# Two ScalarE copies put on VectorE, and a GpSimd addition put ahead of a scaling, in a four-step attention loop

## The chip, the cores and the metric

The kernel runs on one core of a Trainium2 chip. The metric is the device time of one execution in microseconds (us); smaller is better. The engines of the core run their own instruction streams and meet at semaphores: TensorE (PE in the profile, PEld for its weight loads), VectorE (DVE), ScalarE (ACT), GpSimd (POOL) and SyncE (SP), which here only issues transfers.

## What is computed

Eight sequences of 512 rows and 128 features go through a "macaron" block: a feed-forward stage, a linear-attention stage, and the same feed-forward stage again. Each feed-forward stage is itself a two-layer local-attention transformer (8 heads of 64, windows of 64 rows):

```python
x = x + 0.5 * ffn(layernorm(x))
x = x + attn(layernorm(x))
x = x + 0.5 * ffn(layernorm(x))

def _layer(x, wqkv, qs, ksc, wo, lg, lb, w1, b1, w2, b2):   # ffn = two of these
    q, k, v = split(shift_token(x) @ wqkv, 3)
    q = l2norm(q) * qs
    k = l2norm(k) * ksc
    q, k = rotary_xpos(q, k)
    x = x + local_attention(q, k, v) @ wo
    h = norm(shift_token(x)) * lg + lb
    a, g = split(h @ w1 + b1, 2)
    return x + (a * gelu(g)) @ w2 + b2
```

## The kernel before

A **unit** is one sequence in one layer, so a feed-forward stage has 16 units, and the kernel runs that stage twice (`f` is 0 and 1), with the linear-attention stage between. A unit is cut into four **steps** `s` = 0 to 3, one for each tile of 128 rows. The kernel is a software pipeline written out by hand: every engine runs the same function `body(f, i, U0, U1, U2)` with its own part of the work, and at unit `i`, step `s`, it does the projections and the rotation of tile `s` (U0), the scores and the softmax of the tile two steps back (`qs`), the second half of attention of the tile three steps back (`pw`), and pieces of the gated MLP of unit `i - 2` (U2). Units 0 and 1 are written out, units 2 to 9 are a loop, units 10 to 14 are a second loop, unit 15 is written out, and two draining rounds follow. The order on each engine is the order in the source; waits are on semaphores that count up.

The pieces that the change and the prediction touch, by their lines:

- VectorE, `turned(n)` (lines 1142 to 1153): multiplies k (`n` = 1) or q (`n` = 0) in PSUM by the cosine table into `t1` and by the sine table into `rot`. It comes for k near the start of a step and for q near its end.
- GpSimd, `add(n)` (line 1348): adds `t1` and `rot` of k or q. It signals `added[n]`.
- VectorE, lines 1189 and 1161: sums of squares of q and k in each step, and, in the second and last step, a small operation (`bounded_sums`) on the sums of two tiles. ScalarE takes logarithm and exponential (`roots`), VectorE's `inverse_norms` (lines 1166 to 1170) ends with `rn`.
- GpSimd, line 1357: the **scaling**, one multiplication of q and k of the tile one step back by `rn`. In the second and last step it must wait for the `rn` that VectorE writes near the end of that same step.
- TensorE, `turn(n)` (line 759): transposes the scaled k (into the bank `bT[1]`) and q (`bT[0]`) of the tile two steps back. ScalarE copies them to `kT` (line 1006) and `qT` (line 1009); the scores (line 832, behind the masks of line 823) wait for both.
- TensorE, line 889: the product with V into `bT[0]`; ScalarE copies it to `oT` (line 1055). `turn(0)` of the next step, which reuses the bank, and the product with `wo` (line 862) wait for that.
- The MLP's first product (`hidden`, lines 739 to 741) is strewn over the second and third step; VectorE's `gated(1)` (line 1132) is the first VectorE instruction of the third step, it waits for one of these products, and TensorE's `hidden(bM, 2)` waits for it.
- VectorE, line 1195: the maximum of the scores, for which ScalarE's exponentials wait.
- GpSimd, line 1375: divides the probabilities by their sums when VectorE's `rs` (line 1246, the last VectorE instruction of a step) is there.

Of the kernel before, what the change touches and what calls it, by code (L numbers as in the profile page):

```python
# [27 lines left out]
P = 128  # L28
SEQS, N, D = 8, 512, 128
TILES = N // P  # L30
DEPTH, HEADS, DH, WINDOW = 2, 8, 64, 64
INNER = HEADS * DH
PAIRS = HEADS // 2
# [84 lines left out]
def build(nc, t, out):  # L118
    with ExitStack() as ctx:  # L119
        def sb(name, shape, dt=F32):  # L120
            return ctx.enter_context(nc.sbuf_tensor(name, shape, dt))

        def sem(name):
            return ctx.enter_context(nc.semaphore(name))
# [6 lines left out]
        bT = [ps[:, 5, :], ps[:, 6, :]]  # L131
# [34 lines left out]
        kT = sb("kT", [P, PAIRS, WINDOW + N])  # L166
# [7 lines left out]
        oT = sb("oT", [P, PAIRS, P])  # L174
# [72 lines left out]
        qT_ready, kT_ready, qT_evac, kT_evac = sem("qT_ready"), sem("kT_ready"), sem("qT_evac"), sem("kT_evac")  # L247
# [4 lines left out]
        o_ready, oT_evac = sem("o_ready"), sem("oT_evac")  # L252
# [23 lines left out]
        def yt(u, n):  # L276

            return Y[:, bass.ds((u % YSLOTS) * TILES + n, 1), :].rearrange("p a d -> p (a d)")
# [681 lines left out]
        def _(act):  # L960
            def body(f, i, U0, U1, U2):
# [14 lines left out]
                for s in range(TILES):  # L976
                    gA, gS_, gP = g0 + s, g0 + s - 2, g0 + s - 3
                    qs, pw = (U0 if s >= 2 else U1), (U0 if s == 3 else U1)
                    ts = (s - 2) % TILES
# [22 lines left out]
                        act.wait_ge(q_ready, gA + 1)  # L1002
                        nc.scalar.activation(sq[:, 0:INNER], bQ, ACT.Square).then_inc(sq_done[0], 1)
                    if qs:
                        act.wait_ge(kT_ready, gS_ + 1)
                        nc.scalar.copy(kT[:, :, WINDOW + ts * P:WINDOW + (ts + 1) * P],
                                       bT[1].rearrange("p (b c) -> p b c", b=PAIRS)).then_inc(kT_evac, 1)
                        act.wait_ge(qT_ready, gS_ + 1)
                        nc.scalar.copy(qT[:, :, :], bT[0].rearrange("p (b c) -> p b c", b=PAIRS)).then_inc(qT_evac, 1)  # L1009
                    if s == 2 and U2 and drain < 0:  # L1010
# [39 lines left out]
                    if s == 1 and U2 and drain < 0:  # L1050
                        nc.scalar.preload_act_table_set("gelu_and_others")
                        gelu(1, bM, 2)
                    if pw:
                        act.wait_ge(o_ready, gP + 1)
                        nc.scalar.copy(oT[:, :, :], bT[0].rearrange("p (b c) -> p b c", b=PAIRS)).then_inc(oT_evac, 1)
                    if s == 1 and U2 and drain < 0:
# [61 lines left out]
        def _(dve):  # L1118
            def body(f, i, U0, U1, U2):
# [16 lines left out]
                for s in range(TILES):  # L1136
                    gA, gS_, gP = g0 + s, g0 + s - 2, g0 + s - 3
                    qs, pw = (U0 if s >= 2 else U1), (U0 if s == 3 else U1)
# [38 lines left out]
                    def projected():  # L1177

                        dve.wait_ge(wo_ready, gP)
                        nc.vector.tensor_tensor(yt(i - 1, s), bM[:, 0:D], yt(i - 1, s), ALU.add).then_inc(x1_done, 1)  # L1180

                    if s == 2 and U2 and drain < 0:
                        gated(1, bM, 3, 1)
                    if s == 3 and U2 and drain < 0:
# [58 lines left out]
                    if qs:  # L1243
                        dve.wait_ge(exp_done, 2 * gS_ + 2)
                        wait(dve, pn_done, 2 * gS_)
                        nc.vector.reciprocal(rs[:, :], sums[:, :]).then_inc(rs_ready, 1)  # L1246
                    if s < 2 and drain == 0:
                        residuals(dve, f, s, s + 1)
                    if isinstance(i, int) and i < 2:
# [86 lines left out]
        def _(pool):  # L1336
            def body(f, i, U0, U1, U2):
                unit = UNITS * f + i
                g0 = TILES * unit
                for s in range(TILES):  # L1340
                    gA, gS_ = g0 + s, g0 + s - 2
                    qs, sc = (U0 if s >= 2 else U1), (U0 if s >= 1 else U1)
                    ts, tn = (s - 2) % TILES, (s - 1) % TILES

                    def add(n):

                        pool.wait_ge(t_ready[n], 2 * gA + 2)
                        nc.gpsimd.tensor_tensor(rot[:, s, n, :], t1[:, n, :, :].rearrange("p h d -> p (h d)"), rot[:, s, n, :],  # L1348
                                                ALU.add).then_inc(added[n], 1)

                    if sc:

                        pool.wait_ge(norm_step, PAIR_OPS * (2 * unit + (0, 1, 1, 2)[s]))
                        for n in range(2):
                            pool.wait_ge(added[n], gA)
                        both = rot[:, tn, :, :].rearrange("p n (h d) -> p (n h) d", h=HEADS)
                        nc.gpsimd.tensor_tensor(both, both, rn[:, tn // 2, (tn % 2) * 2 * HEADS:(tn % 2 + 1) * 2 * HEADS]  # L1357
                                                .unsqueeze(2).to_broadcast([P, 2 * HEADS, DH]), ALU.mult).then_inc(rot_ready, 1)
                    if U0:
                        add(1)  # L1360
                    if s == 0 and U2:

                        pool.wait_ge(ln_step, norm_base(f, i - 2) + LN_BODY)
                        nc.gpsimd.tensor_tensor(var[:, :], mv[:, :, 1], epsilon[:, :], ALU.add).then_inc(rstd_ready, 1)  # L1364
                        nc.gpsimd.tensor_tensor(mean[:, :], mv[:, :, 0], minus_one[:, :], ALU.mult).then_inc(rstd_ready, 1)  # L1365
                        pool.wait_ge(rstd_ready, 4 * (unit - 2) + 2)
                        nc.gpsimd.tensor_tensor(rstd[:, :], var[:, :], minus_half[:, :], ALU.pow).then_inc(rstd_ready, 1)  # L1367
                        pool.wait_ge(rstd_ready, 4 * (unit - 2) + 3)
                        nc.gpsimd.tensor_tensor(shift[:, :], mean[:, :], rstd[:, :], ALU.mult).then_inc(rstd_ready, 1)  # L1369
                    if qs:  # L1370

                        pool.wait_ge(rs_ready, gS_ + 1)
                        for b in range(2):
                            p4 = pr[:, ts % 2, 4 * b:4 * b + 4, :]
                            nc.gpsimd.tensor_tensor(p4, p4, rs[:, 4 * b:4 * b + 4].unsqueeze(2).to_broadcast([P, 4, P]),  # L1375
                                                    ALU.mult).then_inc(pn_done, 1)
                    if U0:
                        add(0)
                    if s == 1 and U2:

                        pool.wait_ge(h2_in, SHIFTED * (unit - 1))
                        y = Y[:, bass.ds(((i - 2) % YSLOTS) * TILES, TILES), :]
                        bias = b2[:, bass.ds((i - 2) // SEQS, 1), :].rearrange("p a d -> p (a d)")
                        nc.gpsimd.tensor_tensor(y, y, bias.unsqueeze(1).to_broadcast([P, TILES, D]), ALU.add).then_inc(b2_added, 1)  # L1384
                    if s == 3 and U2:

                        pool.wait_ge(ff_evac, unit)
                        pool.wait_ge(b2_added, unit - 1)  # L1388
                        nc.gpsimd.tensor_tensor(Y4[:, slot(i - 2 + SEQS), :].rearrange("p a n -> p (a n)"), ff[:, :],
                                                Y4[:, slot(i - 2), :].rearrange("p a n -> p (a n)"), ALU.add).then_inc(y_final, 1)  # L1390
# [101 lines left out]
```

## Time and profile before

| | |
|---|---|
| time, median of 3 runs | 1555.14 us (1553.92 to 1557.78) |
| the profiled execution | 1556.52 us, of which its span is 1554.7 us |
| PE busy | 1376.0 us (89%) |
| PEld busy | 1124.0 us (72%) |
| ACT busy | 1158.7 us (75%) |
| DVE busy | 1105.5 us (71%) |
| POOL busy | 986.8 us (63%) |
| mean granted TensorE clock | 0.974 of full speed |

The span runs from the first to the last instruction. Busy shares are means over stages that differ: a filling pipeline, a steady loop and a drain, twice, and the linear-attention stage in the middle, from about 690 to 865 us. In a row of the timeline the columns are start, duration, engine, line, operation, and output<-input with sizes; a bracket at its end says how long the engine sat idle before it and what ended that.

### The profile page before, as it was taken

What the parts mean: (1) busy time and instruction counts of PE and PEld (TensorE: products, weight loads), DVE (VectorE), ACT (ScalarE), POOL (GpSimd) and SP (SyncE); (2) the same over time, 40 slices, a digit from 0 to 9 for tenths busy, and PEclk for the clock granted to TensorE, in tenths of its full rate; (3) what the DMA queues carried; (4) which work ended last, traced back from release to release, by engine and by line L of the source; (5) the groups of instructions that cost most, each with busy time, mean ns of one, the idle gap of its engine ahead of it and who ended that gap; (6) DMA issues with size and microseconds to landing.
All of it is one profiled execution on the core that took longest, in us unless ns stands there. A gap on an engine that the chain in (4) does not pass through costs nothing. (4 is left out here: it accounts for less than half of the span.)

```text
span 1554.7 us, 43007 instructions
## 1 busy us (share of the span) xinstructions
PE 1376.0 (89%) x15320; PEld 1124.0 (72%) x15320; DVE 1105.5 (71%) x2362; ACT 1158.7 (75%) x3590; POOL 986.8 (63%) x899
## 2 busy tenths in 40 slices
PE   3679999999999999985879779999999999999985
PEld 2558777777777777774857567777777777787774
DVE  6857777777777777766745567777777777777763
ACT  2588888888888888862445588888888888888872
POOL 2566777777777777752102467777777777777772
PEclk9799999999999999997999899999999999999998
DMA  5011111111111111100000111111111111111111
GB/s 209 21 32 29 37 34 37 37 37 37 37 38 38 37 37 37 31 18 5 1 1 1 31 32 39 38 37 37 36 31 37 37 38 38 37 37 37 31 22 61
DMA packets 89687, 56.39 MB, mean 36 GB/s; under 512 B 72720, under 2 KB 72848, under 8 KB 89488
## 3 DMA queue, kind: packets, MB, share of 16 engines
q1 hardware_dynamic: 88410, 55.16, 15.4%
q8 instruction: 43, 0.70, 0.2%
q10 hardware_dynamic: 1206, 0.29, 0.1%
q14 instruction: 28, 0.23, 0.1%
HBM read 7.21 MB, written 2.10 MB: 6 GB/s over the span
## 5 line engine op out<-in xcount | busy, mean ns | idle before, releaser
L1357 POOL TENSOR_TENSOR rot<-rot,rn 128x1024 f32<-128x1024 f32 x128 | 243.5, 1902 | 290.7 <-DVE rn L1170 284.0
L994 ACT ACTIVATE pr<-ps,nmax 128x128 f32<-128x128 f32 x1024 | 360.8, 378 | 14.5 <-DVE nmax L1195 14.5
L1348 POOL TENSOR_TENSOR rot<-t,rot 128x512 f32<-128x512 f32 x256 | 327.6, 1280 | 16.6 <-DVE rot L1151 16.6
L1375 POOL TENSOR_TENSOR pr<-pr,rs 128x512 f32<-128x512 f32 x256 | 261.6, 1043 | 63.9 <-DVE rs L1246 63.9
L1148 DVE TENSOR_TENSOR t<-ps,ropeL 128x512 f32<-128x512 f32 x256 | 175.3, 685 | 101.2 <-ACT sq L1001 86.4
L994 ACT ACTIVATION_READ_ACCUMULATOR pr<-ps,nmax 128x1 f32 x1024 | 223.6, 218 | 0.0
L752 PE MATMUL ps<-wqkv_hi,hT_hi 128*128 (+1 forms) x384 | 176.0, 458 | 27.3 <-DVE rot L1151 13.6
L1195 DVE TENSOR_REDUCE nmax<-ps 128x8 f32<-128x1024 f32 x128 | 156.5, 1223 | 40.4 <-PE ps L832 37.1
L1151 DVE TENSOR_TENSOR rot<-ps,ropeL 128x512 f32<-128x512 f32 x256 | 174.2, 680 | 0.0
L759 PE MATMUL ps<-ids,rot 128*128 128x128 f32 x1024 | 143.4, 279 | 33.5 <-POOL rot L1357 32.3
L759 PEld LDWEIGHTS ps<-ids,rot 128*128 128x128 f32 x1024 | 120.6, 143 | 62.1 <-POOL rot L1357 47.2
L832 PE MATMUL ps<-kT,qT 64*64 64x128 f32 x4096 | 139.7, 274 | 21.6 <-ACT qT L1009 21.6
L752 PE MATMUL ps<-wqkv_hi,hT_lo 128*128 (+1 forms) x384 | 155.1, 404 | 0.0
L1189 DVE TENSOR_REDUCE ss<-sq 128x16 f32<-128x1024 f32 x128 | 154.8, 1209 | 0.0
L752 PE MATMUL ps<-wqkv_lo,hT_hi 128*128 (+1 forms) x384 | 154.5, 402 | 0.0
L766 PE MATMUL ps<-ids,pr 128*128 128x128 f32 x1024 | 146.2, 280 | 5.0 <-POOL pr L1375 4.9
L889 PE MATMUL ps<-pT,Vm 128*64 128x64 f32 x2048 | 133.5, 228 | 17.8 <-DVE pT L1175 13.3
L832 PEld LDWEIGHTS ps<-kT,qT 64*64 64x64 f32 x4096 | 115.7, 133 | 41.2 <-issue 35.8
L1132 DVE SCALAR_TENSOR_TENSOR yT<-ps,cols,gS 128x512 f32<-128x512 f32 (+1 forms) x96 | 71.4, 745 | 97.6 <-PE ps L741 55.2
L862 PE MATMUL ps<-wo,oT 128*128 (+1 forms) x1024 | 136.2, 276 | 2.1 <-DVE hT_lo L1255 2.1
L766 PEld LDWEIGHTS ps<-ids,pr 128*128 128x128 f32 x1024 | 111.7, 141 | 32.9 <-issue 20.4
L889 PEld LDWEIGHTS ps<-pT,Vm 128*64 128x64 f32 x2048 | 108.3, 137 | 36.9 <-issue 29.7
(172 smaller groups left out, 3042.6 us busy)
## 6 DMA issues: line engine op xcount, KB each, us to landing
Vm<-Vs SPq DMA_DIRECT2D x224, 128.0 KB, 2.3
yst<-Y SPq DMA_DIRECT2D x32, 128.0 KB
h<-Y SPq DMA_DIRECT2D x30, 128.0 KB
yst<-Y SPq DMA_DIRECT2D x32, 112.0 KB
h<-Y SPq DMA_DIRECT2D x32, 112.0 KB
out<-X SPq DMA_DIRECT2D x8, 256.0 KB, 2.0
Y<-in_wqkv SPq DMA_DIRECT2D x2, 768.0 KB, 7.1
X<-in_x SPq DMA_DIRECT2D x1, 1536.0 KB, 6.8
```

The costliest lines, as they stand in the source:

```text
L752: mm = nc.tensor.matmul((bQ, bK, bV)[n], h[:, s * P:(s + 1) * P], w[:, layer, n * INNER:(n + 1) * INNER].rearrange("p a n -> p (a n)"), st ...
L759: mm = nc.tensor.transpose(bT[n][:, c * P:(c + 1) * P], rot[:, ts, n, c * P:(c + 1) * P], eye[:, :])
L766: mm = nc.tensor.transpose(bT[b][:, n * P:(n + 1) * P], pr[:, tp % 2, 4 * b + n, :], eye[:, :])
L832: mm = nc.tensor.matmul(bS[h][toks, pair * P:(pair + 1) * P], qT[head, pair, toks], kT[head, pair, ts * P + w * WINDOW:ts * P + w * WINDOW ...
L889: mm = nc.tensor.matmul(bT[0][head, pair * P + w * WINDOW:pair * P + (w + 1) * WINDOW], (Vs if w else Vm)[:, tp, pair * P + h * DH:pair * ...
L994: e = nc.scalar.activation(pr[:, ts % 2, b, :], bS[h][:, pair * P:(pair + 1) * P], ACT.Exp, bias=nmax[:, 4 * h + pair:4 * h + pair + 1], a ...
L1148: nc.vector.tensor_tensor(t1[:, n, :, :], bank.rearrange("p (h d) -> p h d", h=HEADS), cosines.unsqueeze(1).to_broadcast([P, HEADS, DH]), ...
L1151: nc.vector.tensor_tensor(rot[:, s, n, :].rearrange("p (h c d) -> p h c d", h=HEADS, c=2), bank.rearrange("p (h c d) -> p h c d", h=HEADS, ...
L1195: nc.vector.tensor_reduce(nmax[:, :], bS2, AX.X, ALU.max, negate=True).then_inc(nmax_ready, 1)
L1348: nc.gpsimd.tensor_tensor(rot[:, s, n, :], t1[:, n, :, :].rearrange("p h d -> p (h d)"), rot[:, s, n, :], ALU.add).then_inc(added[n], 1)
L1357: nc.gpsimd.tensor_tensor(both, both, rn[:, tn // 2, (tn % 2) * 2 * HEADS:(tn % 2 + 1) * 2 * HEADS] .unsqueeze(2).to_broadcast([P, 2 * HEA ...
L1375: nc.gpsimd.tensor_tensor(p4, p4, rs[:, 4 * b:4 * b + 4].unsqueeze(2).to_broadcast([P, 4, P]), ALU.mult).then_inc(pn_done, 1)
```

## The change

Three edits. In the second step (`s` = 1) of a unit that has both U0 and U1, the copy to `oT` goes from ScalarE to VectorE, where it is the last instruction of the step. In the third step (`s` = 2) the copy to `kT` goes from ScalarE to VectorE, where it is the first instruction of the step, ahead of `gated(1)` and of `turned(1)`. On GpSimd, the addition of k comes ahead of the scaling in the second and last step, and stays behind it in the first and third.

```diff
@@ ScalarE
                     if qs:
-                        act.wait_ge(kT_ready, gS_ + 1)
-                        nc.scalar.copy(kT[:, :, WINDOW + ts * P:WINDOW + (ts + 1) * P],
-                                       bT[1].rearrange("p (b c) -> p b c", b=PAIRS)).then_inc(kT_evac, 1)
+                        if s != 2:
+                            act.wait_ge(kT_ready, gS_ + 1)
+                            nc.scalar.copy(kT[:, :, WINDOW + ts * P:WINDOW + (ts + 1) * P],
+                                           bT[1].rearrange("p (b c) -> p b c", b=PAIRS)).then_inc(kT_evac, 1)
...
-                    if pw:
+                    if pw and not (s == 1 and U0):
                         act.wait_ge(o_ready, gP + 1)
                         nc.scalar.copy(oT[:, :, :], bT[0].rearrange("p (b c) -> p b c", b=PAIRS)).then_inc(oT_evac, 1)
@@ VectorE
+                    if s == 2 and U0:
+                        ts = (s - 2) % TILES
+                        dve.wait_ge(kT_ready, gS_ + 1)
+                        nc.vector.tensor_copy(kT[:, :, WINDOW + ts * P:WINDOW + (ts + 1) * P],
+                                              bT[1].rearrange("p (b c) -> p b c", b=PAIRS)).then_inc(kT_evac, 1)
                     if s == 2 and U2 and drain < 0:
                         gated(1, bM, 3, 1)
...
                         nc.vector.reciprocal(rs[:, :], sums[:, :]).then_inc(rs_ready, 1)
+                    if s == 1 and pw and U0:
+                        dve.wait_ge(o_ready, gP + 1)
+                        nc.vector.tensor_copy(oT[:, :, :], bT[0].rearrange("p (b c) -> p b c", b=PAIRS)).then_inc(oT_evac, 1)
@@ GpSimd
+                    if U0 and s % 2:
+                        add(1)
                     if sc:
...
-                    if U0:
+                    if U0 and s % 2 == 0:
                         add(1)
```

## Rows read from the trace of the kernel before

**Rows 1.** Busy time by stretch: one unit of each loop, window, length, engines, clock.
```profile
291.51:331.60 40.09, 38.18 (x456) 31.45 (x455) 30.63 (x58) 33.57 (x109) 29.47 (x26) 1.00 0.17 36
571.46:611.29 39.83, 38.12 (x456) 31.39 (x455) 29.72 (x59) 33.52 (x109) 29.52 (x26) 1.00 0.17 36
```

**Rows 2.** Timeline of TensorE, third step of a unit in the first loop.
```profile
293.88 0.66 PE L759 MATMUL ps<-ids,rot 128*128 128x128 f32 x4 [0.94 <-POOL rot L1357]
...
294.84 0.40 PE L741 MATMUL ps<-h2T_lo,w_hi 128*128 128x512 f32 x1
295.07 0.60 PE L759 MATMUL ps<-ids,rot 128*128 128x128 f32 x4
...
296.19 0.15 PEld L739 LDWEIGHTS ps<-h2T_hi,w_hi 128*85 128x85 f32 x1 [0.25 <-DVE yT L1132]
...
297.05 0.41 PE L823 MATMUL ps<-mask,eyeb 64*64 64x512 bf16 x4
297.29 1.04 PE L832 MATMUL ps<-kT,qT 64*64 64x128 f32 x32
```

**Rows 3.** Timeline of VectorE, same unit, from its second to its last step.
```profile
285.63 1.21 DVE L1161 TENSOR_SCALAR ss<-ss 128x32 f32<-128x32 f32 x1
...
291.51 0.19 DVE L1170 SCALAR_TENSOR_TENSOR rn<-rtmp,rn 128x32 f32<-128x32 f32 x1
...
295.38 0.75 DVE L1132 SCALAR_TENSOR_TENSOR yT<-ps,cols,gS 128x512 f32<-128x512 f32 x1 [3.26 <-PE ps L741]
...
299.57 0.68 DVE L1175 COPY pT<-ps 128x512 f32<-128x512 f32 x1
300.17 0.74 DVE L1132 SCALAR_TENSOR_TENSOR yT<-ps,cols,gS 128x512 f32<-128x512 f32 x1
...
307.61 1.23 DVE L1195 TENSOR_REDUCE nmax<-ps 128x8 f32<-128x1024 f32 x1 [0.38 <-PE ps L832]
```

**Rows 4.** Timeline of GpSimd, same unit, second step.
```profile
285.53 1.27 POOL L1348 TENSOR_TENSOR rot<-t,rot 128x512 f32<-128x512 f32 x1
291.92 1.90 POOL L1357 TENSOR_TENSOR rot<-rot,rn 128x1024 f32<-128x1024 f32 x1 [5.13 <-DVE rn L1170]
```

**Rows 5.** Timeline of ScalarE, same unit, third and last step.
```profile
293.79 0.58 ACT L1055 COPY oT<-ps 128x512 f32<-128x512 f32 x1
...
296.25 0.64 ACT L1009 COPY qT<-ps 128x512 f32<-128x512 f32 x1
...
300.10 0.58 ACT L1026 COPY pT<-ps 128x512 f32<-128x512 f32 x1 [0.48 <-PE ps L766]
...
311.31 0.59 ACT L1047 COPY ff<-ps 128x512 f32<-128x512 f32 x1 [0.74 <-PE ps L777]
```

**Rows 6.** Timeline, third step of a unit in the second loop, ScalarE and TensorE.
```profile
576.52 0.64 ACT L1009 COPY qT<-ps 128x512 f32<-128x512 f32 x1
...
577.00 0.41 PE L823 MATMUL ps<-mask,eyeb 64*64 64x512 bf16 x4
577.31 1.10 PE L832 MATMUL ps<-kT,qT 64*64 64x128 f32 x32
```

**Rows 7.** Timeline of VectorE, a second step of the second loop.
```profile
605.62 0.18 DVE L1161 TENSOR_SCALAR ss<-ss 128x32 f32<-128x32 f32 x1
```

**Rows 8.** Timeline of GpSimd and VectorE, unit 10's second step.
```profile
444.77 2.04 POOL L1375 TENSOR_TENSOR pr<-pr,rs 128x512 f32<-128x512 f32 x2
446.76 1.27 POOL L1348 TENSOR_TENSOR rot<-t,rot 128x512 f32<-128x512 f32 x1
...
445.85 0.99 DVE L1161 TENSOR_SCALAR ss<-ss 128x32 f32<-128x32 f32 x1
```

**Rows 9.** Timeline of TensorE, unit 1 of the second pass, third step.
```profile
923.49 1.10 PE L832 MATMUL ps<-kT,qT 64*64 64x128 f32 x32 [0.39 <-ACT qT L1009]
```

**Rows 10.** Timeline of VectorE, unit 0 of the second pass, second step.
```profile
874.45 0.68 DVE L1151 TENSOR_TENSOR rot<-ps,ropeL 128x512 f32<-128x512 f32 x1
...
876.29 0.18 DVE L1161 TENSOR_SCALAR ss<-ss 128x32 f32<-128x32 f32 x1
```

## The prediction

> **What bounds the kernel now.** I read the busy shares first, then the busy time cut into stretches, then the waits of each engine, and last the timeline of one unit, engine by engine. The shares alone mislead: PE stands at 89% because the fill, the middle stage and the drain are thin. One unit of the steady loops tells more [rows 1]: 40.09 us in the first loop and 39.83 us in the second, with TensorE busy for 38.18 and 38.12 us of them at the full granted clock. So under 2 us of a unit are open to any edit that leaves TensorE's work as it is, and this one does.
>
> The waits show where those 2 us lie. The largest is at the start of the third step: the transpose of k starts 0.94 us after TensorE ran dry [rows 2], because the scaling on GpSimd began at 291.92, after 5.13 us of idle time that `rn` ended [rows 4], and `rn` was written by VectorE at 291.51 [rows 3]. From that transpose on, TensorE runs without a wait worth naming until the first step of the next unit; there the path goes over ScalarE (exponentials, squares) to VectorE, whose chain through the second step (squares, `L1161`, maximum, two copies, `h2T_lo`, rotation of q, `inverse_norms`) ends in `rn` again. **The circle** is TensorE, then ScalarE, then VectorE's second step, then the scaling, then TensorE.
>
> One row in that chain is odd. In the first loop `L1161`, a tiny operation on 128x32, takes 1.21 us in the second step [rows 3], and 0.18 us in the second loop [rows 7]. It becomes ready 0.10 us after GpSimd has begun its addition of q, and ends 0.04 us after that addition does (285.53 + 1.27 = 286.80 against 286.84) [rows 3, 4]. So GpSimd's running instruction holds this VectorE instruction off. Of the 64 instances of L1161 17 are held for about 1 us: the second steps of units 3 to 10 in the first pass and of units 2 to 10 in the second.
>
> **The change, part by part.**
>
> *The copy of oT, second step.* ScalarE loses 0.58 us at 293.79 [rows 5]; what follows can start up to that much earlier. VectorE gains a copy of 128x512 from PSUM; that costs 0.68 us, 0.60 us to the next start, as the copy at 299.57 and its successor show [rows 3]. It stands behind everything that leads to `rn`, in a hole: VectorE is idle for 3.26 us until 295.38 [rows 3]. ScalarE took the data at 293.79 without a wait, so VectorE has them by then at the latest, and TensorE wants the bank back only at 295.07 [rows 2]. Cost: nothing, hidden by that hole. 30 instances.
>
> *The copy of kT, third step.* ScalarE loses as much again, so its copy of qT could move from 296.25 by up to 2 x 0.58 = 1.16 us. But the transpose of q ends only at 295.07 + 0.60 = 295.67 [rows 2], so qT moves by about 0.6 us. Does anything wait for qT here? In the first loop no: the scores follow the masks at 0.24 us (297.05, 297.29) [rows 2]. In the second loop that distance is 0.31 us, and qT ended at 577.16, just ahead of the scores [rows 6]. That is 0.07 us to gain, in units 10 to 15 of both passes: 12 x 0.07 = **0.8 us less**. Further on ScalarE's lead is lost, because its next copy of the probabilities waits for TensorE anyway (0.48 us at 300.10) [rows 5].
>
> On VectorE the new copy is a new wait ahead of `gated(1)`, `turned(1)` and all else of the third step. The transpose of k ends at 293.88 + 0.66 = 294.54 [rows 2]. VectorE sees a product of TensorE 0.14 us after its end (294.84 + 0.40 = 295.24, against 295.38) [rows 2, 3]. So the copy runs from 294.68, the next start is possible at 295.28, and `gated(1)` starts at 295.38 as now, held by the product that it waited for before. That is a cover of 0.10 us and no more. If the follower needed the full 0.68 us and a fresh 0.14 us, it would start at 295.50, 0.12 us late, and TensorE would feel it, because the weights of line 739 already wait 0.25 us for `gated(1)` [rows 2]: 28 units x 0.12 = 3.4 us. A gain is excluded, since `gated(1)` still waits for the same product. Between 0 and 3.4 us I take **0**, by the copy at 299.57, whose successor, another `gated`, started 0.60 us after it [rows 3].
>
> *The addition of k, second and last step.* It costs 1.27 us as before [rows 4], and moves from behind the scaling into the 5.13 us in which GpSimd waits for `rn`. Everything that GpSimd does after the scaling comes up to 1.27 us earlier: the division of the probabilities, the addition of q, the next step's scaling. TensorE waits for none of these in the steady loops; the one scaling it does wait for starts when `rn` comes, as now. Gain: nothing. The price could lie in L1161. In the last step the moved addition can run beside it; held there for at most 1.27 us, L1161 delays the maximum at 307.61, which now sits idle for 0.38 us first [rows 3], by at most 0.89 us, and ScalarE's exponentials with it, which have 0.74 us of waiting in their midst (311.31) [rows 5]. So at most 0.15 us in each of 28 units comes through, 4.2 us; I take 0, since the hold would have to be full; without ScalarE's cover it would be up to the 0.89 us. In the second step L1161 is held by the addition of q, as now; that the moved addition follows directly is a rival below.
>
> *The filling units.* In unit 1 of each pass ScalarE also normalises later sequences and the scores wait 0.39 us for qT in the third step [rows 9]. ScalarE is ahead by up to 1.16 us there, but VectorE now copies kT before it rotates k, so I take 0.3 of the 0.39 us, twice: **0.6 us less** (0 to 0.8 us). In unit 0 the moved addition starts when `rot` is written at 874.45 + 0.68 = 875.13, ends 1.27 us later at 876.40, and L1161 is ready at 876.29 [rows 10]: 0.11 us late, twice: **0.2 us more**. That VectorE waits for kT in unit 0's third step costs nothing by its rows' order, since the scores and not VectorE end that step.
>
> **Sum:** -0.8 - 0.6 + 0.2 = -1.2 us. The profiled execution took 1556.52 us (span 1554.7, 1.8 around it) and would take 1555.3; it is 1.4 us above the median of the runs shown, 1555.14, which becomes 1553.9. The bounds of the unknown costs make that 1553.7 at the one end (0.2 us more from qT) and 1561.5 at the other (3.4 and 4.2 us).
>
> **The rivals.**
>
> *Slower, by GpSimd's hold on VectorE.* L1161 waits in the second step for the addition of q to end. Until now GpSimd stood idle after that; now the moved addition follows at once, its operands long there. If it gets in ahead of the waiting L1161, that is held for one more addition, 1.27 us, on the chain that ends in `rn`. It decides at that one change-over, in 17 units: 17 x 1.27 = 21.6 us, **1575 us**. Against it: in unit 10 L1161 was held by the division, which another GpSimd instruction followed without a gap (446.76), and it ended at 446.84, at the change-over [rows 8]; the two other cases of that kind, in unit 2 and unit 10 of the second pass, ended there too. So VectorE got in between. Chance 0.08. The Trainium skill, page "SBUF — State Buffer", section "SBUF: two separate sides", says that VectorE and GpSimd share a pair of SBUF ports as an exclusive lock: who starts first holds it for the whole instruction, and the other is blocked. By that rule alone an addition that starts first would block L1161 again, 1575 us; the trace agrees on the blocking (1.21 us against 0.18) and shows the change-over going to VectorE.
>
> *Slower, by the new wait in front of gated(1).* If the copy of kT makes `gated(1)` later by more than 0.21 us, 28 units cost over 5.9 us and the sign turns; at 0.3 us 8.4 us, 1562.3 us, **some 1562 us**. For it: the cover is 0.10 us, and TensorE waits for `gated(1)` already. Against it: all that I can add up from the rows is 0.12 us. Chance 0.08.
>
> *Faster, by L1161 set free.* It misses its slot by 0.10 us. If something moves it or GpSimd by that much, the first loop's units cost what the second loop's do: 40.09 - 39.83 = 0.26 us [rows 1], 17 times 4.4 us, **1549.5 us**. Against it: the additions that move lie behind, not ahead of, the one that blocks, and the start of that one is set by VectorE and ScalarE. Gains that I don't see are counted here too. Chance 0.20.
>
> *The change does only what it says.* ScalarE gets 1.16 us less work in a unit and GpSimd waits less, and both wait for others instead. That is my forecast, with 0.64 (0.14 of it for the small delay of `gated(1)`).
>
> **How the numbers follow.** About 0.3%, 4.7 us, is what a measurement of this kernel can tell from no change. The likeliest case gives 1553.9 us. Faster by more than that: 0.20; within: 0.64; slower: 0.08 + 0.08 = 0.16. The range takes in the free L1161 below (1549.5, and a margin) and, above, the bounds of the two unknown costs, most of the second rival with them: 1548.5 to 1562; what lies out is the rival of 1575 us and little else.
>
> **What would show it.** Right: ScalarE's wait for the probabilities in the third step (0.48 us) grows; VectorE's 3.26 us hole holds two copies; GpSimd's wait for `rn` falls from 5.13 to about 3.9 us; a unit stays at 40.1 and 39.8 us; TensorE's 0.94 us stays. Wrong: L1161 at 2.5 us in the second step (first rival), `gated(1)` starting later than 0.14 us after the end of line 741's product (second), L1161 at 0.18 us in the first loop or TensorE's wait of 0.94 us shrunk (third).

## The result, and the profile after

The changed kernel takes **1548.3 us** (median of 8 runs, 1544.25 to 1549.55) against 1554.53 us of the kernel before on the same chip (8 runs, 1551.69 to 1557.96). The ratio is 0.9954, with a 95% interval of 0.9941 to 0.9966: 7.1 us less (5.3 to 9.2). It is faster by more than 0.3%, and 0.2 us below the low end of the forecast's range. The profiled execution took 1548.84 us, with a span of 1547.0 us. The busy times of its page:

```profile
PE 1373.5 (89%) x15320; PEld 1122.9 (73%) x15320; DVE 1164.7 (75%) x2424; ACT 1135.5 (73%) x3528; POOL 988.3 (64%) x899
```

Busy time by stretch, one unit of the first loop and two of the second (against [rows 1]; same columns):

```profile
286.00:325.97 39.97, 38.18 (x456) 31.43 (x455) 32.82 (x60) 32.85 (x107) 29.57 (x26) 1.00 0.17 36
485.38:525.41 40.03, 38.24 (x456) 31.47 (x455) 31.91 (x61) 33.04 (x109) 29.55 (x26) 1.00 0.17 36
525.41:564.98 39.57, 37.99 (x456) 31.36 (x455) 30.96 (x61) 32.44 (x105) 29.58 (x26) 1.00 0.17 36
```

TensorE's work is the same, 38.18 us; the first loop's unit is 0.12 us shorter, and the second loop's units now differ among themselves. Timeline of that first unit's second and third step, TensorE, VectorE, GpSimd and ScalarE in turn (against [rows 2 to 5]):

```profile
288.22 0.66 PE L759 MATMUL ps<-ids,rot 128*128 128x128 f32 x4 [0.79 <-POOL rot L1368]
...
289.18 0.40 PE L741 MATMUL ps<-h2T_lo,w_hi 128*128 128x512 f32 x1
...
280.11 1.21 DVE L1162 TENSOR_SCALAR ss<-ss 128x32 f32<-128x32 f32 x1
...
286.00 0.19 DVE L1171 SCALAR_TENSOR_TENSOR rn<-rtmp,rn 128x32 f32<-128x32 f32 x1
...
286.53 0.64 DVE L1255 COPY oT<-ps 128x512 f32<-128x512 f32 x1
288.92 0.69 DVE L1186 COPY kT<-ps 128x512 f32<-128x512 f32 x1 [1.75 <-PE ps L759]
289.73 0.75 DVE L1133 SCALAR_TENSOR_TENSOR yT<-ps,cols,gS 128x512 f32<-128x512 f32 x1
...
301.41 1.30 DVE L1162 TENSOR_SCALAR ss<-ss 128x32 f32<-128x32 f32 x1
302.63 1.21 DVE L1201 TENSOR_REDUCE nmax<-ps 128x8 f32<-128x1024 f32 x1
...
280.01 2.50 POOL L1357 TENSOR_TENSOR rot<-t,rot 128x512 f32<-128x512 f32 x2
286.27 1.90 POOL L1368 TENSOR_TENSOR rot<-rot,rn 128x1024 f32<-128x1024 f32 x1 [3.75 <-DVE rn L1171]
...
290.05 0.59 ACT L1010 COPY qT<-ps 128x512 f32<-128x512 f32 x1
291.51 0.68 ACT L973 ACTIVATE gS<-ps,cols 85x512 f32<-85x512 f32 x1 [0.86 <-PE ps L741]
...
294.45 0.59 ACT L1027 COPY pT<-ps 128x512 f32<-128x512 f32 x1 [0.48 <-PE ps L766]
```

Two copies stand in VectorE's hole; the addition of k has moved into GpSimd's wait (two additions from 280.01, the wait 3.75 us instead of 5.13). The row that matters is the scaling: it starts at 286.27, 0.08 us after the end of `rn` (286.00 + 0.19 = 286.19). Before, it started 0.22 us after (291.51 + 0.19 = 291.70, against 291.92) [rows 3, 4]. TensorE's wait falls with it, from 0.94 to 0.79 us. And L1162 (L1161 before) is still held for 1.21 us, now in the last step too (1.30 us).

The kernel before holds the comparison in its own trace. In unit 0, which is written out, its scaling also started 0.08 us after `rn` (35.63 + 0.19 = 35.82, against 35.90):

```profile
35.63 0.19 DVE L1170 SCALAR_TENSOR_TENSOR rn<-rtmp,rn 128x32 f32<-128x32 f32 x1
...
35.90 1.90 POOL L1357 TENSOR_TENSOR rot<-rot,rn 128x1024 f32<-128x1024 f32 x1 [8.65 <-DVE rn L1170]
```

```
before  L1355 REGISTER_ALU                           waits norm_step
        L1355 EVENT_SEMAPHORE                        waits added1
        L1357 TENSOR_TENSOR rot<-rot,rn 128x1024     waits added0
        L1348 TENSOR_TENSOR rot<-t,rot 128x512       waits t_ready1

after   L1357 TENSOR_TENSOR rot<-t,rot 128x512       waits t_ready1
        L1366 EVENT_SEMAPHORE                        waits added1, added0
        L1368 TENSOR_TENSOR rot<-rot,rn 128x1024     waits norm_step
```

Before, the wait for `norm_step` stood on a register instruction, and the scaling came behind it and behind a wait-only one. After, the moved addition has the count worked out earlier, and the scaling itself waits. The trace has these two instructions too, in the view of their line (POOLq; duration in ns, first and last start). Between `rn` and the scaling of [rows 3, 4]:

```profile
L1355 POOLq ALU_OP  x1: 32/32/32, 291.7 to 291.7; - x1
L1355 POOLq EVENT_SEMAPHORE  x1: 17/17/17, 291.8 to 291.8; - x1
```

In all 26 loop units of the kernel before they start 0.03 to 0.04 us and 0.11 us after the end of `rn`; in the changed kernel nothing of GpSimd's lies between. That is my theory of the gain, and the experiments try it against its rivals.

### The profile page after: what moved, and what is told of

The parts are those of the page before. It is cut to its first block and busy times, and to the rows that moved or that the text cites. A ratio compares the mean times of both kernels' runs of the same rounds, so it can differ in the third digit from the quotient of the medians.

```text
span 1547.0 us, 42955 instructions
## 1 busy us (share of the span) xinstructions
PE 1373.5 (89%) x15320; PEld 1122.9 (73%) x15320; DVE 1164.7 (75%) x2424; ACT 1135.5 (73%) x3528; POOL 988.3 (64%) x899
## 5 line engine op out<-in xcount | busy, mean ns | idle before, releaser
L889 PE MATMUL ps<-pT,Vs 128*64 128x64 f32 x2048 | 129.6, 222 | 0.0
```

The source lines that it names most:

```text
L889: mm = nc.tensor.matmul(bT[0][head, pair * P + w * WINDOW:pair * P + (w + 1) * WINDOW], (Vs if w else Vm)[:, tp, pair * P + h * DH:pair * ...
```

## The experiments

"Gap" is the time from the end of `rn` to the scaling in the second step of the loops' units; the periods are the mean distances of `rn` in the second step over units 2 to 9 and 10 to 15, both passes, from each kernel's profile. "Held" counts, of units 11 to 15 of both passes (10 units), those in which L1161 is held for the length of an addition (1.3 us) in the second step; the second loop's mean depends on it. A ratio is to runs of the kernel before on the same chip, whose medians are 1554.53 to 1555.03 us.

| kernel | median us | ratio to before (95%) | gap | first loop | second loop | held |
|---|---|---|---|---|---|---|
| before | 1554.53 | | 0.22 | 40.12 | 39.84 | 0 |
| changed | 1548.30 | 0.9954 (0.9941 to 0.9966) | 0.08 | 39.97 | 39.86 | 7 |
| order only | 1550.06 | 0.9967 (0.9955 to 0.9979) | 0.08 | 39.96 | 39.87 | 3 |
| copies only | 1553.29 | 0.9987 (0.9974 to 0.9999) | 0.22 | 40.12 | 39.97 | 8 |
| waits turned | 1552.59 | 0.9983 (0.9971 to 0.9995) | 0.08 | 40.01 | 39.90 | 6 |
| register back | 1550.22 | 0.9969 (0.9954 to 0.9983) | 0.16 | 40.04 | 39.83 | 5 |
| start ordered, before | 1553.94 | 0.9993 (0.9981 to 1.0006) | 0.22 | 40.12 | 39.93 | 4 |
| start ordered, changed | 1549.15 | 0.9950 (0.9932 to 0.9967) | 0.08 | 39.97 | 39.91 | 9 |
| sums later | 1545.57 | 0.9932 (0.9913 to 0.9950) | 0.08 | 39.75 | 39.69 | 0 |
| combined | 1543.82 | 0.9922 (0.9905 to 0.9940) | 0.08 | 39.78 | 39.71 | 0 |
| sums later, no copies | 1549.17 | 0.9965 (0.9953 to 0.9978) | 0.08 | 39.90 | 39.83 | 0 |
| sums later, before | 1551.26 | 0.9975 (0.9965 to 0.9984) | 0.22 | 39.93 | 39.85 | 0 |
| sums later, kT only | 1546.84 | 0.9942 (0.9929 to 0.9956) | 0.08 | 39.77 | 39.69 | 0 |
| sums later, oT only | 1544.41 | 0.9931 (0.9917 to 0.9944) | 0.08 | 39.78 | 39.70 | 0 |

### Which part of the change

**Order only**: the GpSimd part of the diff alone.

> The kernel before with GpSimd's addition of k ahead of the scaling in the second and last step, and no copy moved. My theory: nearly all of the 7 us comes from here, because the register instruction that stood between the wait for norm_step and the scaling is now executed earlier; the scaling in the second step starts 0.08 us after rn instead of 0.22, the unit's period in the first loop falls from 40.09 to about 39.95, and with some 30 units (fill and drain among them) the time falls by 4 to 6 us, to about 1549 to 1551. The rival, that the two copies taken off ScalarE bring the gain, expects no more than 1 us here and a period of 40.1.

**Copies only**: the other two parts alone.

> The two copies on VectorE, with GpSimd's order as in the kernel before. My theory: the scaling still starts 0.22 us after rn and the first loop's period stays at 40.1; only the waits for qT go, so 0 to 2 us are gained, 1553 to 1555. The rival (the copies bring the gain) expects 4 to 7 us, 1548 to 1551, with a period under 40.0 in the first loop.

The order alone brings 5.1 us (3.3 to 7.0) and all of the first loop's 0.16 us; the copies alone bring 2.0 us (0.2 to 4.0) and nothing in the first loop. The rival fell. The copies' 2 us don't show in the mean period of either loop. In a unit of the second loop without the hold on L1161 they are worth 0.13 us (39.70 against 39.83, see below), but this profile has the hold in 8 of 10. Its units 0 and 1 are shorter (94.39 against 95.30 us) at a higher granted clock (0.88 against 0.86 of full speed, means over stretches at 1.2 and 2.4 GHz), which no run shows to be the copies' doing. So the place of the 2 us stays open.

### The register instruction, without the move and with it undone

**Waits turned**, on the kernel before:

```diff
+                        if s % 2:
+                            for n in range(2):
+                                pool.wait_ge(added[n], gA)
                         pool.wait_ge(norm_step, ...)
-                        for n in range(2):
-                            pool.wait_ge(added[n], gA)
+                        if s % 2 == 0:
+                            for n in range(2):
+                                pool.wait_ge(added[n], gA)
```

> The kernel before, in which GpSimd in the second and last step waits for the additions first and for norm_step last, so that the register instruction lies ahead of the wait that ends late; nothing is moved between engines, and the addition of k stays behind the scaling. My theory of the register instruction: the scaling starts some 0.08 us after rn, the period in the first loop falls to about 39.95, and the time by some 4 us, to 1550 or 1551. The rival, that the gain needs the addition to fill GpSimd's hole before rn (so that the addition no longer stands behind the scaling), expects no change here, 1554 to 1555 with a period of 40.1.

**Register back**, on the changed kernel; the built program again has a register instruction that waits for `norm_step` ahead of the scaling:

```diff
                         for n in range(2):
-                            pool.wait_ge(added[n], gA)
+                            pool.wait_ge(added[n], gA + n * (s % 2))
```

> The changed kernel with one value in GpSimd's waits written differently (the wait for the second addition counts one further, which is true by then), so that a register instruction again stands between the wait for norm_step and the scaling in the second and last step; the addition of k stays ahead and the copies stay on VectorE. My theory: the scaling starts 0.2 us or more after rn, the period in the first loop is 40.05 to 40.15 again and the 4 us are lost, 1552 to 1554. The rivals (the copies, or the earlier addition) expect the changed kernel's 1548 to 1549 and a period of 39.96.

Timelines of VectorE, GpSimd and TensorE at one `rn` of the first loop, of waits turned:

```profile
289.85 0.19 DVE L1170 SCALAR_TENSOR_TENSOR rn<-rtmp,rn 128x32 f32<-128x32 f32 x1
...
290.12 1.90 POOL L1361 TENSOR_TENSOR rot<-rot,rn 128x1024 f32<-128x1024 f32 x1 [4.98 <-DVE rn L1170]
...
292.08 0.66 PE L759 MATMUL ps<-ids,rot 128*128 128x128 f32 x4 [0.79 <-POOL rot L1361]
```

and of register back:

```profile
291.92 0.19 DVE L1171 SCALAR_TENSOR_TENSOR rn<-rtmp,rn 128x32 f32<-128x32 f32 x1
...
292.27 1.90 POOL L1368 TENSOR_TENSOR rot<-rot,rn 128x1024 f32<-128x1024 f32 x1 [3.84 <-DVE rn L1171]
...
294.23 0.55 PE L759 MATMUL ps<-ids,rot 128*128 128x128 f32 x3 [0.89 <-POOL rot L1368]
```

In waits turned GpSimd still has its long hole, and yet the gap is 0.08, TensorE's wait 0.79 and the period 40.01 us: 0.11 of the 0.15 us. In register back the addition is moved, and yet the gap is 0.16, TensorE's wait 0.89 and the period 40.04. So the gap is made by the instructions between wait and scaling, and the first loop's period follows it; the last 0.04 us come with the moved addition. The gap counts them: 0.08 with none, 0.16 with one register instruction (register back), 0.17 with one wait-only instruction (waits turned, written-out units), 0.22 with one of each. Register back's, at the `rn` shown:

```profile
L1366 POOLq ALU_OP  x1: 32/32/32, 292.1 to 292.1; - x1
```

In time the two missed their numbers: waits turned brought 2.6 us (0.8 to 4.5), not 4, and its written-out units now have a gap of 0.17 instead of 0.08 (a wait-only instruction waits there for `norm_step` and one addition, ahead of the scaling); register back kept 4.8 of the 7.1 us, and the loss of 2 us is inside the intervals. The gaps and the first loop's periods carry this verdict.

The Trainium skill, page "Perfetto Trace Analysis", section "GPSIMD Engine Instruction", has an instruction decoded and put into a wait queue, where it sits until its semaphores are there, while the sequencer decodes the next one. The 0.08 and 0.22 us agree with that, if a scaling that waits itself is decoded by then and one behind a waiting register instruction is not; no row shows the decoding itself.

### The start of the execution

The two profiles also differ by 3.1 us before the first `rn` (it started at 35.63 before and at 32.56 after), in a stretch that the change doesn't touch. In the kernel before, GpSimd's first subtraction started while VectorE wrote the first normalised rows, and these took 4.21 us:

```profile
6.25 1.47 ACT L1095 CAST wqkv_hi<-Y 128x1536 fp32r<-128x1536 f32 x1 [4.22 <-DMA Y<-in_wqkv]
...
7.63 4.21 DVE L336 TENSOR_SCALAR Y<-X,mean,rstd 128x128 f32<-128x128 f32 x4
...
7.80 3.46 POOL L1395 TENSOR_TENSOR wqkv_lo<-Y,wqkv_hi 128x1536 fp32r<-128x1536 f32 x1 [7.35 <-ACT wqkv_hi L1095]
```

**Start ordered, before** and **changed** get one line each:

```diff
+            pool.wait_ge(a_ln, TILES)
             split(0)
```

> The kernel before, in which GpSimd's first subtraction (the low part of the first weights) waits until VectorE has finished the first four normalised rows. My theory: of the 7.7 us between the two profiles some 3.1 are a matter of chance in the first 12 us, namely whether that subtraction starts while VectorE writes those rows and holds it for 3 us; with the order fixed the first rn ends at 32.6 in every run, the longer of the two groups of times that the kernel before shows goes, and the median falls by 1.5 to 3 us, to about 1552. The rival, that the earlier start is an effect of the change, expects a first rn at 35.8 still, or no gain of time.

> The changed kernel with the same order at the start. My theory: first rn at 32.6, the median about 1546.5, and the distance to the kernel before with the same order is the change's own effect without that chance: 5 to 6 us. The rival (the change brought the early start) expects this kernel at the changed kernel's 1548.3 and the distance to the kernel before with the same order at 3 to 4 us.

The late start is not the change's doing: register back, with all three edits, had it too (first `rn` ended at 35.93), copies only and waits turned did not. It goes with the landing of the first weights: ScalarE's cast of them started at 6.25 and 6.58 us in the two late starts, and at 7.36 us or later in the nine profiles without the line that started early. In both profiles above with the line the cast came late too (8.51 and 7.16 us), so that `rn` ends at 32.65 in both doesn't show what the line does. Combined, a kernel below, has the line as well, and there it shows: the cast came early, the subtraction waited for VectorE's rows, these took 1.12 us, and the first `rn` ended at 32.28.

```profile
6.47 1.47 ACT L1096 CAST wqkv_hi<-Y 128x1536 fp32r<-128x1536 f32 x1 [4.45 <-DMA Y<-in_wqkv]
...
8.87 3.42 POOL L1408 TENSOR_TENSOR wqkv_lo<-Y,wqkv_hi 128x1536 fp32r<-128x1536 f32 x1 [8.42 <-DVE Y L336]
```

But what the order is worth I had wrong: 1.1 us less in the kernel before (3.0 less to 0.9 more), nothing seen in the changed one. Units 0 and 1 then took 96.90 us instead of 95.30, at a granted clock of 0.83 instead of 0.86, so half of the lead was gone at unit 2. With equal starts the two kernels are 4.8 us apart in the medians and 4.2 in the spans (1552.5, 1548.3). By the distances of `rn`, those 4.2 us are 1.0 in the first filling, 2.0 in the rest of the first pass (0.7 of it in the second loop, where the kernel before had L1161 held in four units this time), 0.7 up to the second pass, 0.6 in its filling, 1.0 in its rest, and 1.0 given back behind the last `rn`. The 1.0 us of the first filling can't be put down to the change: TensorE's 793 products there took it 1.2 us longer in the kernel before, at a lower granted clock. Busy time from the first `rn` to that of unit 2, start ordered, before and changed:

```profile
32.65:129.55 96.90, 73.29 (x793) 59.84 (x793) 68.94 (x156) 64.68 (x217) 55.58 (x44) 0.83 0.14 31
32.64:128.51 95.87, 72.11 (x793) 59.03 (x793) 70.42 (x160) 63.42 (x214) 55.67 (x44) 0.84 0.15 31
```

In the second filling it holds over more profiles: 79.0 to 79.3 us in the four with the moved addition (changed, order only, register back, start ordered, changed), 79.5 to 79.9 in the four without (before, copies only, waits turned, start ordered, before), at a granted clock of 0.94 to 0.96 in either group. A reason that the rows offer is that in these units the scalings queue behind one another on GpSimd. From unit 0 of the two, the kernel before first:

```profile
34.59 2.50 POOL L1348 TENSOR_TENSOR rot<-t,rot 128x512 f32<-128x512 f32 x2
37.22 1.90 POOL L1357 TENSOR_TENSOR rot<-rot,rn 128x1024 f32<-128x1024 f32 x1
```

```profile
32.72 1.90 POOL L1368 TENSOR_TENSOR rot<-rot,rn 128x1024 f32<-128x1024 f32 x1 [1.86 <-DVE rn L1171]
34.58 1.27 POOL L1357 TENSOR_TENSOR rot<-t,rot 128x512 f32<-128x512 f32 x1
35.99 1.90 POOL L1368 TENSOR_TENSOR rot<-rot,rn 128x1024 f32<-128x1024 f32 x1
```

With one addition out of the way, the next scaling starts at 35.99 instead of 37.22.

### The hold on L1161, and a faster kernel

In the changed kernel's second loop L1162 is held in some units and not in others, and the unit that ends with that `rn` is long or short with it (40.03 and 39.57 us in the windows above). VectorE and GpSimd in these two units:

```profile
519.41 1.32 DVE L1162 TENSOR_SCALAR ss<-ss 128x32 f32<-128x32 f32 x1
...
519.42 2.50 POOL L1357 TENSOR_TENSOR rot<-t,rot 128x512 f32<-128x512 f32 x2
...
559.31 0.18 DVE L1162 TENSOR_SCALAR ss<-ss 128x32 f32<-128x32 f32 x1
...
559.32 2.53 POOL L1357 TENSOR_TENSOR rot<-t,rot 128x512 f32<-128x512 f32 x2
```

**Sums later** (on the changed kernel; **sums later, before**: on the kernel before):

```diff
-                    if s % 2 and U0:
+                    if s == 3 and U0:
                         bounded_sums()
...
                         if s == 1 or drain == 0:
                             pT_copy(1)
+                    if s == 1 and U0:
+                        bounded_sums()
```

> The changed kernel with the bounding of the sums in the second step moved behind the two copies of pT on VectorE, so that GpSimd's additions no longer hold it for 1.2 to 1.3 us ahead of the maximum. My theory: that hold lies on the path to rn in both loops (VectorE has no idle time from the sums to rn), and what gave the second loop's gain back; the maximum starts about 1 us earlier, rn about 0.3 us earlier (ScalarE's root is next), and the period falls to about 39.7 in both loops: 4 to 8 us less than the changed kernel, 1540 to 1544. The rival, that TensorE's order and ScalarE's chain set rn and the hold is hidden, expects 1548 with periods of 39.96 and 39.85.

> The kernel before with nothing but the sums bounded behind the copies of pT in the second step. My theory: the hold of 1.21 us lies on the path in the first loop of the kernel before too, and the second loop has no such hold there (0.18), so the first loop's period falls by 0.2 to 39.9 and the second's stays at 39.83; with 8 units a pass the time falls by 3 to 4 us, to about 1551. The rival (the hold is on the path only once the addition is early) expects 1554 to 1555 and 40.1.

Sums later, timeline of VectorE in a second step:

```profile
284.86 0.17 DVE L1162 TENSOR_SCALAR ss<-ss 128x32 f32<-128x32 f32 x1
```

The hold is decided: out of GpSimd's way the operation takes 0.17 us, and the periods fall by 0.22 and 0.17 us in the changed kernel, by 0.19 in the first loop alone of the kernel before. The hold lay on the path. With 1545.6 us, 10.6 less than before (7.8 to 13.5), sums later beats both kernels; I had expected 4 to 8 us below the changed kernel, and the periods of 0.22 and 0.17 us less, over some 30 units, can't give more than 6.

What the hold took back in the changed kernel's second loop was the gain of the copies and not that of the gap. The units show it one by one (a unit behind one of the other kind is longer or shorter still, as 40.03 and 39.57 above). Without the hold a unit takes 39.83 us in the kernel before and in order only, and 39.70 in copies only and in the changed kernel: the copies count and the gap doesn't. With it, it takes 40.03 us in start ordered, before and in copies only, 39.96 in register back and 39.90 in the changed kernel: the gap counts and the copies don't. Nor is that hold the change's alone, since the kernel before had it in 0 of 10 units in one profile and in 4 in another. What ends the wait in a unit without the hold is ScalarE's gelu (line 973), for which TensorE's product of line 739 waits right behind the transposition of k. The second loop without the hold, before and then order only:

```profile
453.96 0.69 ACT L973 ACTIVATE gS<-ps,cols 128x512 f32<-128x512 f32 x1
...
454.72 0.48 PE L739 MATMUL ps<-h2T_hi,w_hi 128*128 128x512 f32 x1
```

```profile
487.83 0.69 ACT L973 ACTIVATE gS<-ps,cols 128x512 f32<-128x512 f32 x1
...
488.57 0.50 PE L739 MATMUL ps<-h2T_hi,w_hi 128*128 128x512 f32 x1
```

The gelu ends 0.07 us ahead of the product in the one (454.65) and 0.05 in the other (488.52). The transposition starts at 454.31 and 488.05, so the product follows it by 0.41 us in the one and by 0.52 in the other: what the shorter gap gave is waited for again. In the changed kernel's first loop, where L1162 is held in every unit, the gelu ended at least 0.26 us ahead, and the product followed the transposition by 0.41 us.

**Combined** adds the ordered start, and `inverse_norms` ahead of `turned(0)` in the second step:

```diff
+                    if s == 1 and U0:
+                        inverse_norms()
                     if U0:
                         turned(0)
...
-                    if s == 1 and U0:
-                        inverse_norms()
```

> The changed kernel with the ordered start, the bounding of the sums behind the copies of pT, and in the second step the three steps of the inverse norm ahead of the product of q with its cosines and sines, which stood 1.2 us of VectorE's time ahead of them. My theory: rn then follows ScalarE's root, some 0.7 us earlier than in the changed kernel, and the period falls to 39.3 to 39.5: 1530 to 1540 in all. The rival, that the product of q then comes late for TensorE's next group of products (its bank) and takes the gain back, expects the period of the run with the bounding moved alone.

Timeline of VectorE and TensorE at one `rn`:

```profile
286.19 0.19 DVE L1171 SCALAR_TENSOR_TENSOR rn<-rtmp,rn 128x32 f32<-128x32 f32 x1
...
287.72 0.50 PE L752 MATMUL ps<-wqkv_hi,hT_hi 128*128 x1 [0.60 <-DVE rot L1152]
```

The rival was right: TensorE now waits 0.60 us for the bank that `turned(0)` reads, in place of the 0.79 us for the scaling, and the periods stay at 39.78 and 39.71. It can't be told from sums later in time.

### What the copies are worth once the hold is gone

**Sums later, no copies; kT only; oT only**: sums later with both copies, the one of oT, or the one of kT back on ScalarE.

> GpSimd's addition of k ahead of the scaling and the sums bounded behind the copies of pT, with both disputed copies on ScalarE as in the kernel before. My theory: in the steady loops the copies are worth no more than the 0.07 us wait for qT that they end, so the periods are 39.75 in the first loop and 39.7 to 39.8 in the second, and the time is 0 to 2 us above the run that has the copies on VectorE too (1545.6), that is 1545.5 to 1548. The rival, that ScalarE's relief carries the gain, expects periods some 0.1 above these and 1549 or more.

> As the run with the sums bounded later, but of the two copies only the one of kT is on VectorE. The copy of kT is the one that ends the wait for qT (0.07 us in the second loop), so my theory expects periods of 39.75 and 39.69, as with both copies, and 1545 to 1546.5; the rival that the copy of oT carries what the copies bring expects this at the time of the run without copies.

> As the run with the sums bounded later, but of the two copies only the one of oT is on VectorE. My theory: the wait for qT is back, the second loop's period is 0.05 to 0.1 longer than with both copies (39.75 to 39.8), and the time is that of the run without copies, 1546 to 1548; the rival that the copy of oT carries the copies' share expects 39.69 and 1545.5.

Timeline of ScalarE and TensorE in a third step of the second loop, no copies:

```profile
533.14 0.64 ACT L1009 COPY qT<-ps 128x512 f32<-128x512 f32 x1
...
533.61 0.41 PE L823 MATMUL ps<-mask,eyeb 64*64 64x512 bf16 x4
533.92 0.62 PE L832 MATMUL ps<-kT,qT 64*64 64x128 f32 x13
```

oT only:

```profile
530.64 0.63 ACT L1009 COPY qT<-ps 128x512 f32<-128x512 f32 x1
...
531.58 0.41 PE L823 MATMUL ps<-mask,eyeb 64*64 64x512 bf16 x4
531.82 0.39 PE L832 MATMUL ps<-kT,qT 64*64 64x128 f32 x8
```

Here my theory fell, in two ways. Without copies the periods are 0.15 and 0.14 us longer, not 0 to 0.07: the scores start 0.31 us behind the masks instead of 0.24, and that wait of 0.07 us costs twice its length. Beside sums later, TensorE in the second loop is 0.07 to 0.08 us late at the first of the scores' products and 0.11 to 0.14 at the sixth, and stays 0.11 to 0.16 us late to the end of the unit (why the products stand further apart, I did not settle). And the copy of oT does as well as that of kT: either takes some 0.5 us off ScalarE ahead of qT, which then ends 0.55 us before the scores (530.64 + 0.63 = 531.27, against 531.82). The second copy adds nothing that shows. With the hold gone the shorter gap is worth little: by the table, sums later, before and no copies are 0.03 and 0.02 us apart in the periods, where the gap differs by 0.14.

## Why the prediction was wrong

The forecast, 1.2 us less and no change that can be told, is wrong by one step: *"TensorE waits for none of these in the steady loops; the one scaling it does wait for starts when `rn` comes, as now. Gain: nothing."* The scaling did not start when `rn` came, but 0.22 us after it. The numbers stood in [rows 3, 4], 291.70 and 291.92, and I used both without subtracting them. What the runs showed in its place: 0.14 us less of a gap in each loop unit, 0.15 us less of a period in the first loop, most of it (0.11 us) from the instructions ahead of the scaling alone, and in the second loop 0.13 us in the units with the hold (40.03, 39.90) and nothing in those without. TensorE's wait of 0.94 us shrank to 0.79, which the prediction had named as a sign of its third case (chance 0.20, gains that it didn't see counted in), but not by the cause that it gave there. From the `rn` of unit 2 to that of unit 10 the gain is 2.9 us in both passes together, and the second filling adds some 0.6; where the rest of the 7.1 us (5.3 to 9.2) comes from is not shown.

- **Copy of oT:** right. 0.64 us in VectorE's hole, and gated(1) not later.
- **Copy of kT, the cover:** right. `gated(1)` starts 0.15 us after the end of line 741's product (289.18 + 0.40 = 289.58, against 289.73); the forecast said 0.14, and the second rival, gated(1) late, didn't come.
- **Copy of kT, the wait for qT:** right in kind, mis-sized and then hidden. The 0.07 us are worth 0.13 us in a unit of the second loop without the hold (39.83, 39.70), but the second loop's mean stayed (39.84, 39.86), because L1162 was held there in 7 of 10 units.
- **Where ScalarE's lead goes:** I said that the wait of 0.48 us for the probabilities grows. It stayed at 0.48, and the lead is lost earlier, at a gelu that waits 0.86 us for line 741.
- **L1161 in the last step:** about as bounded (at most 1.27 us). It is held for 1.30 us, the maximum's idle 0.38 us is gone (302.63, no wait), and ScalarE's wait in the midst of its exponentials falls from 0.74 to 0.29 us: the cover that the forecast counted on. No run sets it free, so its price is not measured.
- **The filling units:** 0.4 us less in all was too small for the second filling alone (some 0.6 us), and [rows 10] led me to count the moved addition as a cost there. What the first filling gained is not shown, since the granted clock differed.
- **Slower, by GpSimd's hold in the second step:** it didn't come. Two additions follow one another from 280.01, and L1162 got in after the first (1.21 us, not 2.5).
- **Faster, by L1161 set free:** not what the change did, but its price was near: 4.4 us forecast, 3.9 (2.5 to 5.4) measured when it was set free in the kernel before. That is partly luck: the forecast took 0.26 us a unit from the difference of the loops, and the first loop's period fell by 0.19.

## What to carry over

From the end of what an engine waits for to its start, take the distance in every important hand-over and compare it with the same pair elsewhere in the trace; 0.22 us beside 0.08 us is a cost to ask after. In a loop, write the wait that ends last after those that need a count worked out, or put an instruction ahead that has the same count worked out, and look at the built program's list for register and wait-only instructions between a wait and its operation. Before you count on a shorter wait, look at what else the waiting engine's next operation needs: where the gelu ended 0.05 us ahead of it, 0.14 us less of a gap was worth nothing. And when one wait on the circle is shortened, look at which short operations on it another engine's long ones now meet.

## What the runs showed of the hardware

An operation of 128x32 that takes 0.18 us alone took 1.21 to 1.32 us beside GpSimd's addition, and whether it is held is decided very finely: in the rows above it starts 0.01 us ahead of the addition by the profile both times, and is held once (519.41) and not the other time (559.31). The Trainium skill, page "SBUF — State Buffer", section "SBUF: two separate sides", says that of GpSimd and a VectorE operation of certain kinds (in a 2-port mode, or with two inputs in SBUF) the one that starts first has the shared port pair for its whole instruction. The two lengths agree with an exclusive hold; which of the two was first can't be read from starts 0.01 us apart. At the start of the execution VectorE's four rows of L336 took 4.21 us beside GpSimd's subtraction of 3.46 us, and 1.12 us where it came behind them. Ahead of GpSimd's scaling, one instruction that only works out a register or only waits cost 0.08 to 0.09 us once its wait had ended (a gap of 0.16 and 0.17 us against 0.08).
